# One block pipeline for projection, norm and router; slots gathered by token number, results stored straight to the output

### Which function is being tuned?

```python
def rmsnorm(x, w, eps=1e-06):
    return w * (x * jax.lax.rsqrt(jnp.mean(x * x, axis=-1, keepdims=True) + eps))

def moe(x, gate_w, gate_b, W1, b1, W2, b2):
    logits = x @ gate_w.T + gate_b
    top = jnp.argmax(logits, axis=-1)
    onehot = jax.nn.one_hot(top, N_EXPERTS, dtype=x.dtype)
    h = jax.nn.relu(jnp.einsum('btd,ehd->bteh', x, W1) + b1)
    y = jnp.einsum('bteh,edh->bted', h, W2) + b2
    return jnp.einsum('bted,bte->btd', y, onehot)

# in the second block, x already layer-normed
x = x + mla_attention(rmsnorm(x, norm1_w), ...)     # 16 heads of 16, causal, 128-wide latent
x = x + moe(rmsnorm(x, norm2_w), gate_w, gate_b, W1, b1, W2, b2)
# outside: x = x + block(layernorm(x))
```

### Which lines change?

In `attention` the heads of a group are interleaved in DRAM, so that a group's parts are loaded in 6 transfers and its values in one; group 0 comes in two pieces of columns (0 to 511, and the rest), queries from SyncE's queue and keys from ScalarE's. `attention_out` becomes a pipeline over 8 blocks of 512 tokens: projection, statistics, scaling, transposes, router products and choice of expert, with the scaled row and the residual of a token stored side by side as one row of 512 numbers in `scr_rows`. `experts` computes, by products of one-hot matrices in bfloat16, which token stands in each of the 38 x 128 places; GpSimd gathers each slot's rows by these numbers, and after the output products VectorE adds bias and residual, and the rows are scattered to the output. Places that no token has repeat a token of their slot, or another one. The loops over slots are unrolled. `latents` and the host's layouts follow the interleaving.

```diff
 def attention
-    LOAD = (HQ * 6 + 1) * 16
+    LOAD = 7 * 16
+    PIECES = ((0, BLK), (BLK, L))
+        def load_heads(eng, g, p, done):
+            b, rows = group_of(g)
+            for s, r in enumerate((0, 3, 5)):
+                part = slice(r * HD, (r + 3 - s) * HD)
+                eng.dma_start(qs[p][part].rearrange("p j t -> p (j t)"),
+                              scr["qs"][s, b, rows].rearrange("(d j) t -> d (j t)", j=HQ)
+                              .unsqueeze(0).broadcast_to([3 - s, HD, HQ * L])).then_inc(done, 16)
+                eng.dma_start(ks[p][part].rearrange("p j t -> p (j t)"),
+                              scr["ks"][0:3 - s, b, rows].rearrange("s (d j) t -> s d (j t)", j=HQ)).then_inc(done, 16)
+        def load_piece(eng, name, tile, cols, done):
+            b, rows = group_of(0)
+            for s, r in enumerate((0, 3, 5)):
+                for c in range(3 - s):
+                    eng.dma_start(tile[(r + c) * HD:(r + c + 1) * HD, :, cols[0]:cols[1]],
+                                  scr[name][s if name == "qs" else c, b, rows, cols[0]:cols[1]]
+                                  .rearrange("(d j) t -> d j t", j=HQ)).then_inc(done, 16)
...
+            for c, cols in enumerate(PIECES):
+                load_piece(sp, "qs", qs[0], cols, first_in[c])
+            load_values(sp, 0, 0, first_in[1])
...
-            pe.wait_ge(q_in[0], LOAD)
+            pe.wait_ge(first_in[0], 2 * 6 * 16)
             for x in range(LEAD):
+                if x == SUB:
+                    pe.wait_ge(first_in[1], (2 * 6 + 1) * 16)
 def attention_out
+            def store(j):
+                sp.wait_ge(rowed, SUB * (j + 1))
+                sp.wait_ge(added, SUB * (j + 1))
+                sp.dma_start(scr["rows"][j * BLK:(j + 1) * BLK, :].rearrange("(a p) d -> p a d", p=P), rows[j % RB][:])\
+                  .then_inc(rows_st[j % RB], 16)
...
+            for j in range(J + 2):
+                if j < J:
+                    project(j)
+                if j >= 2:
+                    gates(j - 2)
+                if 1 <= j <= J:
+                    features(j - 1)
...
+            for j in range(J + 1):
+                if j < J:
+                    act.wait_ge(root_in, j + 1)
+                    act.activation(root_of[:, four(j)], power[:, four(j)], ACT.Sqrt).then_inc(root, 1)
+                if j + 1 < J:
+                    residual(j + 1)
+                if j < J:
+                    scale_rows(j)
+                if j:
+                    evict(j - 1)
...
+            for j in range(J):
+                sums(j)
+                if j >= 3:
+                    choose(j - 3)
+                dve.wait_ge(root, j + 1)
+                dve.reciprocal(scale4[:, four(j)], root_of[:, four(j)]).then_inc(scaled, 1)
 def experts
-            for t in range(NT):
-                pool.indirect_dma_start(scr["sorted"][:, :], bass.IndirectOffsetOnAxis(ap=slot[:, t:t + 1], axis=0),
-                                        rows[:, t, :], None).then_inc(scattered, 16)
+            def gather(s):
+                for a in range(ST):
+                    pool.indirect_dma_start(hs[s % HB][:, a, :], None, scr["rows"][:, :],
+                                            bass.IndirectOffsetOnAxis(ap=to[:, ST * s + a:ST * s + a + 1], axis=0))\
+                        .then_inc(hs_in[s % HB], 16)
+            pool.wait_ge(ready, 1)
+            for s in range(HB):
+                gather(s)
             for s in range(SLOTS):
...
+                    if a:
+                        pool.wait_ge(ys_st[s % 2], 16 * (s // 2 * ST + a))
+                    elif s:
+                        pool.wait_ge(ys_st[1 - s % 2], 16 * ST * ((s - 1) // 2 + 1))
+                    pool.indirect_dma_start(token_rows, bass.IndirectOffsetOnAxis(ap=to[:, ST * s + a:ST * s + a + 1], axis=0),
+                                            ys[s % 2][:, a, :], None).then_inc(ys_st[s % 2], 16)
+                if s + HB < SLOTS:
+                    gather(s + HB)
...
+            dve.tensor_tensor(at_high[:], by_expert(high[:], PL), lanes[:, 0:PL].unsqueeze(1).broadcast_to([P, NT, PL]),
+                              ALU.is_equal).then_inc(at_high_done, 1)
+            dve.wait_ge(at_high_done, 1)
+            dve.tensor_tensor(parts[:, :, 1, :], at_high[:], by_expert(tiles_no, PL), ALU.mult).then_inc(tile_done, 1)
+            for c in range(NT // CHUNK):
+                own_c = slice(c * CHUNK, (c + 1) * CHUNK)
+                dve.tensor_tensor(at_low[:, own_c, :], low[:, own_c].unsqueeze(2).broadcast_to([P, CHUNK, P]),
+                                  lanes.unsqueeze(1).broadcast_to([P, CHUNK, P]), ALU.is_equal).then_inc(low_done, 1)
...
+            for t in range(NT):
+                if t % CHUNK == 0:
+                    pe.wait_ge(low_done, t // CHUNK + 1)
+                last = pe.matmul(pn, at_low[:, t, :], parts[:, t, :, :], start=t == 0, stop=t == NT - 1)
+            last.then_inc(n_mm, 1)
...
+                    dve.tensor_tensor(yb[u][:, a, :], py[a][:, 0:D], b2[:, bass.ds(e * D, D)], ALU.add).then_inc(biased, 1)
+                    dve.wait_ge(biased, ST * s + a + 1)
+                    if s >= 2 and a == 0:
+                        dve.wait_ge(ys_st[u], 16 * ST * (s // 2))
+                    dve.tensor_tensor(ys[u][:, a, :], yb[u][:, a, :], hs[s % HB][:, a, D:2 * D], ALU.add).then_inc(ys_done, 1)
```

More of the change, by code:

```diff
@@ L1251, in attention @@
     q_in = [sem(f"at_q_in{p}") for p in range(2)]
+    first_in = [sem(f"at_first_in{c}") for c in range(2)]
     on_st = [sem(f"at_on_st{u}") for u in range(2)]
@@ L1288, in _ @@
                 sp.dma_start(tile[:], w[name]).then_inc(consts, 16)
[L1289 to L1306, removed]
+            for c, cols in enumerate(PIECES):
+                load_piece(sp, "qs", qs[0], cols, first_in[c])
+            load_values(sp, 0, 0, first_in[1])
+            for g in range(1, G):
+                if g >= 2:
+                    sp.wait_ge(pv_mm, (g - 1) * NU + PV_AHEAD)
+                load_heads(sp, g, g % 2, q_in[g % 2])
+                load_values(sp, g, g % 2, q_in[g % 2])
         @block.gpsimd
@@ L1545, in _, with load @@
         def _(sp):
-            sp.dma_start(wo[:], w["wo"]).then_inc(weights, 16)
[L1547 to L1551, removed]
+            def load(j):
+                sp.dma_start(yt[j % YB][:], scr["at"][:, j * BLK:(j + 1) * BLK].rearrange("(k p) t -> p k t", p=P))\
+                  .then_inc(y_in[j % YB], 16)
@@ new lines, in store @@
+            def store(j):
[3 more added lines that the diff above has]
+                  .then_inc(rows_st[j % RB], 16)
+            sp.dma_start(wo[:], w["wo"]).then_inc(weights, 16)
+            load(0)
+            load(1)
+            for tile, name in small:
+                sp.dma_start(tile[:], w[name]).then_inc(weights, 16)
@@ L1553, in _ @@
+            for j in range(2, YB):
+                load(j)
+            for j in range(J):
+                if j + YB < J:
+                    sp.wait_ge(mm, SUB * (j + 1))
+                    load(j + YB)
+                if j:
+                    store(j - 1)
+            store(J - 1)
+            for v in range(RB):
+                sp.wait_ge(rows_st[v], 16 * ((J - 1 - v) // RB + 1))
         @block.gpsimd
         def _(pool):
[L1555 to L1558, removed]
@@ L1559, in _ @@
-            pool.wait_ge(cleared, 4 * 16)
+            for j in range(J):
+                if j >= RB:
+                    pool.wait_ge(rows_st[j % RB], 16 * (j // RB))
+                for a in range(SUB):
+                    t = SUB * j + a
+                    pool.wait_ge(summed, t + 1)
+                    pool.tensor_tensor(rows[j % RB][:, a, D:2 * D], acc[j % 2][:, a, :], x1[:, t, :], ALU.add)\
+                        .then_inc(added, 1)
         @block.tensor
         def _(pe):
-            pe.sem_inc(mm, M)
@@ L1564, in _, with project @@
[L1564 to L1567, removed]
-                    for a in range(SUB):
[L1569 to L1573, removed]
+            def project(j):
+                pe.wait_ge(y_in[j % YB], 16 * (j // YB + 1))
+                for a in range(SUB):
+                    t = SUB * j + a
+                    if t >= 3:
+                        pe.wait_ge(summed, t - 2)
+                    for k in range(KD):
+                        last = pe.matmul(po[t % 3], yt[j % YB][:, k, a * P:(a + 1) * P], wo[:, k, :],
+                                         start=k == 0, stop=k == KD - 1)
+                    last.then_inc(mm, 1)
@@ new lines, in gates, with features @@
+            def gates(j):
+                pe.wait_ge(stored, KD * (j + 1))
+                if j >= 2:
+                    pe.wait_ge(read, j - 1)
+                for a in range(SUB):
+                    for k in range(KD):
+                        last = pe.matmul(pg[j % 2][:, a * NE:(a + 1) * NE], ht[j % 2][:, k, a * P:(a + 1) * P], gw[:, k, :],
```

(131 more changed lines are left out.)

464 lines of the change are left out of this document (236 added, 228 removed).

### Where does the old version spend its time?

One profiled execution on the slowest core, in us unless ns is written; L12 is line 12 of the kernel. 1 busy time (PEld: TensorE's weight loads), 2 busy tenths in 40 slices (PEclk: granted clock), 3 DMA queues, 4 the chain that ended last, 5 costly groups with the idle time before them and its releaser, 6 DMA issues. The chain is left out here.

```text
span 3366.7 us, 49972 instructions
## 1 busy us (share of the span) xinstructions
PE 2546.2 (76%) x14969; PEld 1563.1 (46%) x15057; DVE 2124.4 (63%) x3585; ACT 1773.2 (53%) x3626; POOL 1191.5 (35%) x838
## 2 busy tenths in 40 slices
PE   5788637777787777727725999899899999346996
PEld 2333227777777677623311333333333332345885
DVE  6665459999999999174445777677677774230001
ACT  3333388888888884131210666666566667222221
POOL 0101137767776776333540221221222222112111
PEclk9998759989988999868865999999999999757998
DMA  3333366656565654402322010110101100323334
GB/s 129 114 108 133 119 119 119 119 118 118 118 121 115 121 114 80 155 29 91 115 96 78 4 52 8 56 38 23 57 26 34 56 4 6 114 104 105 112 106 138
DMA packets 236437, 292.27 MB, mean 87 GB/s; under 512 B 25488, under 2 KB 179728, under 8 KB 231504
## 3 DMA queue, kind: packets, MB, share of 16 engines
q1 hardware_dynamic: 228592, 271.54, 30.8%
q0 software_dynamic: 7648, 18.40, 1.7%
HBM read 198.10 MB, written 96.77 MB: 88 GB/s over the span
## 5 line engine op out<-in xcount | busy, mean ns | idle before, releaser
L1491 DVE TENSOR_REDUCE at_pmx<-at_p 128x1 f32<-128x512 f32 (+3 forms) x1280 | 724.9, 607 | 306.4 <-PE at_p L1347 149.1
L1470 ACT ACTIVATE at_p<-at_p 128x1024 f32<-128x1024 f32 (+3 forms) x640 | 544.1, 893 | 275.8 <-PE at_p L1413 146.5
L876 POOL TENSOR_TENSOR sc_ring<-sc_ring,sc_ct 128x1024 f32<-128x1024 f32 x256 | 560.2, 2188 | 297.4 <-DVE sc_ring L802 297.4
L829 DVE TENSOR_TENSOR_SCAN sc_ring<-sc_ring,sc_inp 128x1088 f32<-128x1088 f32 x256 | 616.6, 2409 | 0.1
L682 PE MATMUL sc_py<-sc_ring,sc_ident 128*128 128x128 f32 x4096 | 559.3, 294 | 4.5 <-POOL sc_ring L876 4.5
L1347 PE MATMUL at_p<-at_k,at_q 96*128 96x512 bf16 (+3 forms) x1280 | 433.2, 367 | 150.6 <-DMA at_v<-scr_v 76.8
L682 PEld LDWEIGHTS sc_py<-sc_ring,sc_ident 128*128 128x128 f32 x4096 | 521.8, 205 | 5.4 <-POOL sc_ring L876 4.7
L1347 PEld LDWEIGHTS at_p<-at_k,at_q 96*128 96x128 bf16 x1280 | 116.0, 98 | 545.1 <-DVE at_pmx L1491 417.0
L666 PE MATMUL sc_inp<-sc_diag,sc_ut 96*128 96x272 bf16 (+4 forms) x1536 | 184.1, 258 | 242.0 <-DVE sc_ring L829 212.2
L1409 PE MATMUL at_p<-at_q,at_k 128*128 128x512 bf16 (+3 forms) x1193 | 338.4, 349 | 14.5 <-ACT at_p L1470 9.3
L733 ACT ACTIVATE sc_ring<-sc_dl,sc_decay 128x256 f32<-128x256 f32 x768 | 335.9, 499 | 0.0
(11 more groups left out here) (236 smaller groups left out, 3647.2 us busy)
## 6 DMA issues: line engine op xcount, KB each, us to landing
sc_ct<-scr_ct SPq DMA_DIRECT2D x32, 1024.0 KB, 7.1
sc_ut<-scr_ut SPq DMA_DIRECT2D x192, 128.0 KB, 5.5
ex_w<-in_w SPq DMA_DIRECT2D x19, 1024.0 KB, 5.3
sc_diag<-scr_dg SPq DMA_DIRECT2D x192, 68.0 KB, 5.1
scr_ut<-pj_ut SPq DMA_DIRECT2D x24, 512.0 KB, 3.8
scr_zs<-pj_zs SPq DMA_DIRECT2D x8, 1024.0 KB, 4.5
scr_xc<-pj_xc SPq DMA_DIRECT2D x8, 1024.0 KB, 4.8
scr_dl<-pj_dl SPq DMA_DIRECT2D x8, 1024.0 KB, 4.6
```

Source lines behind the costliest of these rows:

```text
L829: dve.tensor_tensor_scan(flat, flat, inp[b][:, 0:WS], 0.0, ALU.mult, ALU.add).then_inc(scan_done, 1)
L876: pool.tensor_tensor(g, g, own, ALU.mult).then_inc(c_done, 1)
L1470: act.activation(pt[n % 2][:, 2 * s:2 * s + 2, dk * P:], p2[s][:, :, dk * P:], ACT.Exp, scale=float(HD) ** -0.5).then_inc(e_done, 1)
L1491: dve.tensor_reduce(pmx[:, qb % 2, a, j, kc:kc + 1], p1[j % 2][:, 0:width], AX.X, ALU.max)\
```

### How long did it take before?

| part of the profile before | value |
|---|---|
| time, median of three runs | 3364.38 us |
| profiled execution's time, its span | 3368.45 us, 3366.7 us |
| TensorE busy (matmul) | 2546.2 us, 76% |
| VectorE busy | 2124.4 us, 63% |
| ScalarE busy | 1773.2 us, 53% |
| GpSimd busy | 1191.5 us, 35% |
| DMA, all queues | 292.27 MB, mean 87 GB/s |
| first transposes for the router (L1763) | 2961.77 us |
| first expert slot's transposes (L1790) | 3057.70 us |
| last output products of the slots (L1815) begin | 3321.34 us, 10.38 us long |

### Did it help?

The edit saved 3.2% of the run time.

The changed kernel takes 3257.11 us (median of four runs, 3251.22 to 3259.27), the kernel before, beside it, 3363.86 us. The ratio is 0.968, with a 95% interval of 0.9663 to 0.9697: 106.7 us less. The profiled execution's span is 3256.9 us against 3366.7 us, 109.8 us less.

| stretch | before, us | after, us | gain, us |
|---|---|---|---|
| start to the last product of the stage before attention | 1718.3 | 1724.8 | -6.5 |
| to attention's last GpSimd product | 1154.5 | 1120.9 | 33.6 |
| to the first projection | 36.6 | 26.0 | 10.6 |
| to the last router product | 92.7 | 69.1 | 23.6 |
| to the end of the counting products | 4.4 | 5.1 | -0.7 |

A forecast was written before the change was run, and what follows sets the result against it. In the changed stretches waits at the seams of stages, not any engine's rate, were taken to bound the kernel. Gains of 33 + 47 + 25 = 105 us from 3364 gave 3259 us, range 3228 to 3296.

The forecast's parts named there:

- three seams between stages: Before attention, between attention and the first slot, and after the last scatter: waits shrink by 33, 47 and 25 us, sum 105.
- unchanged pace of the slots: In the 19 expert slots nothing but TensorE sets the pace, so nothing changes there; a slot takes 14.25 us.
- The first load of attention: Before attention's first product: about 55 us for 25 loads on one queue; two queues win about 28, simple shapes perhaps more; 33.
- Between attention and the first slot: Scatters and read-back go, transposes and gates join the projection's pipeline, the statistics chain is shorter: first slot 47 us sooner.
- The pipeline's 24 us: After attention: 45 us of transposes and gates move into the projection's pipeline, where TensorE's busy time sums to 73.5 us.
- The computation of places and the gathers: Before the first slot: small and wide VectorE operations, one-hot products and two gathers, some 28 us, replace 51 us, mostly scatters.
- The tail: After the last scatter's landing: read-back, addition and store fall away as results go straight to out, about 25 us.
- The feared chain of scatters: In the slots: scatters waiting for each other, plus gathers, at 20 us a slot give 3368 us; slower by over 0.2%: 0.04.

### Why was the prediction right, and where its terms were not?

The time was forecast at 3259 us and measured at 3257.1, as a sum of three seams between stages, before attention, between attention and the first expert slot, and behind the last slot: 33 + 47 + 25 us. The direction, the seams and the unchanged pace of the slots were right (14.25 us a slot before and after). The sum came out partly by errors that cancel: the traces have 33.6, 62.5 and 19.1 us, 1.1 us in the slots, less 6.5 us by which the unchanged scan ahead of attention happened to run longer in the profiled execution. That it lies within 2 us of the measured time is luck to that extent.

**The main cause of the outcome** is that the time between stages was cut, not work on any engine. TensorE's busy time went only from 2546.2 to 2540.2 us, and VectorE's and GpSimd's rose (2124.4 to 2133.5 and 1191.5 to 1220.4), while the stretches before attention, between attention and the first slot, and behind the last slot became 33.6, 62.5 and 19.1 us shorter. The largest of them joins two stages into one, drops a bulk fill that held up the first loads, and computes where the rows go instead of scattering them.

**The first load of attention: right size, wrong reason.** I had taken 25 transfers on one queue for the price, about 55 us of it (TensorE's wait of 76.8 us less 17.4 for the change of stage is 59.4), and hoped that two queues would halve it; the simple shapes stood there only as a possible addition. With the same bytes loaded in 7 transfers on one queue, cut by an outermost count of three, two or one, the kernel took 3300.9 us; with 13 transfers on that same queue, 12 of them cut by 16 rows, 3263.8 us. So the shape of the transfers is the main cause, 37.0 us, and the two column pieces and the second queue together add some 7 to 10 us to it. The Trainium skill, page Trainium Kernel Development and Optimization, section Key Constraints, says that several issuing queues share the same 16 engines and save only issue time. In the trace of the changed kernel 12 issues take 7.86 us, 0.65 us each; the second queue alone was not tried. With the new loads alone in the kernel before, it took 24.7 us less (30.7 by the stretch in the trace). After the whole change the wait before the first product is 43.6 us shorter and the gain is only 33.6. Of the difference 7.1 us are known: the faster start meets VectorE still setting constants (5.2 us), and then the values (1.9 us). The remaining 3 us are not accounted for: with the first group's load changed so that no wait follows the first product, attention still took 1074 to 1075 us from that product on, against 1069 in the kernel before.

**Between attention and the first slot: the step that failed is the size, 47 us for 62.5.** Of the 47 us, 23 stood for the computation of each token's place and the fetching of the rows (51 less 28), so 24 for the pipeline; the traces have 29.0 and 23.6 (less 0.7 around the counting products), and 10.6 us ahead of the first projection that the forecast did not have. Its largest omission is thus the blank fill of the sorted rows, about 5 MB read and written at the very moment when the projection's first loads are issued. With nothing changed in the kernel before but the place of that fill, it took 3342.7 us instead of 3361.0. I read it off no row, because GpSimd's four issues are not on the chain that ended last. That run shortened the way to the first projection by 18.0 us, 14.6 of them behind the first issue, where the fill had crowded the DMA engines. The changed kernel keeps 10.6: it waits for four more loads of constants, and its first issue comes 3.6 us later than in that run, for a reason that no run shows. One row was misread without effect on the sum: 3006.6 us is the end of the counting products, the router's had ended at 3002.2.

The pipeline's 24 us were met, but not as meant: it was sized as if overlapping transposes and router products with the projection were the gain. With that overlap undone the kernel took 3263.9 us, some 7 to 10 us more, and the stretch from the first projection to the last router product 79.9 us instead of 69.1; before it was 92.7 us. The larger part, 12.8 us, comes with the join of two stages into one, in which 20.5 us of idle TensorE between the two passes are gone; statistics, load buffers and the missing change of stage were not tried apart. The computation of places and the gathers took 22.1 us, where I had put 28. That these replace the 32 scatters (51.1 us) is read from the two traces alone; no run put the scatters back.

**The tail: 25 us forecast, 19.1 us in the trace.** The step took all that follows the last landing for saved, 28.4 us less a little. But the last landing now comes 5.4 us behind TensorE's end instead of 3.1, since scatters wait for each other, and about 7 us of the program's end remain behind it. With read-back and store put back the kernel took 24.5 us more, and this stretch 22.4.

**The feared chain of scatters did not bind.** The strongest way to end slower was that each scatter waits for the landing of the one before, 20 us a slot. GpSimd had to wait so before 2 of 38 scatters only; a scatter with its landing takes 2.4 us at the median and 3.9 at most, and a slot with its two has 14.25.

### What carries over to other kernels?

Before counting issues or adding queues for a slow load, look at the share of the DMA engines beside its GB/s: the load that kept one or two tenths of them busy here was cut along an outermost count of three or two, and another cut of the same bytes saved 37.0 us. At a change of stage, list everything that is issued in the first microseconds on every queue, also what is off the chain: a bulk fill that no product waits for held the loads here that the first product waits for. And a forecast of a pipeline should ask what of the gain would be there without overlap; here it was more than half of the stretch's gain, 12.8 of 23.6 us.

### What did the runs show of the hardware?

- Nine tenths of the DMA engines busy does not mean full rate: cut by 16 rows, queries and keys went at 117 to 127 GB/s; the next slice, just ahead of the landing of the 128-row load of the values, reached 280 GB/s at the same share.
- The pass of transposes and router products had a granted clock of 0.50, the lower of the two levels (1.2 GHz), over its whole length in the kernel before, where TensorE had been idle for 20.5 us ahead of it and was then busy for 40.8 of 44 us. As a pass of its own behind the projections it had 0.58, mixed with them 0.82.
- In the kernel before GpSimd issued the indirect transfers of 128 rows one every 1.27 us; the 32 in a row took 40 us, and the last landed 2.8 us after its issue began.
